# A two-layer graph-attention block: weight columns, first thresholds, evacuations and quantising moved between engines and steps

**Profiler page.** How to read it: one execution, slowest core, us unless ns; L and a number is a source line. 1 busy time by engine, 2 the same in 40 slices (tenths; PEclk the granted TensorE clock), 3 DMA queues, 4 the chain that set the end, 5 groups by cost and what they waited for, 6 DMA issues and landing times.

```text
span 608.0 us, 20899 instructions
## 1 busy us (share of the span) xinstructions
PE 568.9 (94%) x9462; PEld 474.7 (78%) x9462; DVE 527.8 (87%) x671; ACT 467.7 (77%) x361; POOL 93.2 (15%) x163
## 2 busy tenths in 40 slices
PE   2799996999989999999999999999899999998997
PEld 2476656999989999999999999999898755543443
DVE  4769899999999999999999999999998799994221
ACT  2769999999999999999999999998910247765000
POOL 2424049302000000000000120000100043340000
PEclk9979998999999999999999999999899999999999
DMA  8948752120201104102101101011007000001122
GB/s 309 363 165 340 282 199 32 73 73 2 72 11 64 72 3 141 67 7 71 64 11 72 54 22 71 26 49 72 3 15 267 2 0 2 2 2 52 70 77 80
DMA packets 16377, 51.04 MB, mean 84 GB/s; under 512 B 5152, under 2 KB 5408, under 8 KB 13216
## 3 DMA queue, kind: packets, MB, share of 16 engines
q1 hardware_dynamic: 15904, 49.70, 22.2%
q10 hardware_dynamic: 384, 0.00, 0.0%
HBM read 45.36 MB, written 4.33 MB: 82 GB/s over the span
## 4 chain that ended last, share of the span: by engine, by line
ACT 33%; DVE 28%; PE 24%; issue 8%; DMA 6%; POOL 1%; ACTq 0%; DVEq 0%; POOLq 0%
ACT region L548 31%; PE bank L1146 9%; DVE region L835 9%; DVE region L827 6%; PE bank L1025 6%; DMA s1row<-s_rows 3%; DVE sums L845 2%; PE bank L1126 2%; DMA region<-in_adj 2%; PE bank L1198 2%; DVE region L972 1%; DVE region L981 1%; DVE lnst L985 1%; DVE vtmp L879 1%; PE bank L1130 1%
## 5 line engine op out<-in xcount | busy, mean ns | idle before, releaser
L1126 PE MATMUL bank<-vparts,region 128*128 128x132 f16 x4096 | 368.1, 222 | 15.5 <-DVE sums L845 7.0
L1126 PEld LDWEIGHTS bank<-vparts,region 128*128 128x128 fp8e4 x4096 | 364.6, 97 | 19.2 <-issue 19.1
L1130 PE MATMUL bank<-vparts,adjT 128*128 128x66 f16 x4096 | 367.4, 193 | 0.6 <-issue 0.6
L1130 PEld LDWEIGHTS bank<-vparts,adjT 128*128 128x128 fp8e4 x4096 | 363.9, 98 | 0.0
L548 ACT ACTIVATE region<-s1row,sharps 128x2048 fp8e4<-128x2048 f32 x180 | 341.8, 1992 | 4.0 <-DMA s1row<-s_rows 4.0
L835 DVE TENSOR_TENSOR region<-region,adjT 128x2048 uint32<-128x2048 uint32 x64 | 146.6, 2290 | 1.4 <-DVE region L827 0.2
L827 DVE TENSOR_SCALAR region<-s1row,negs 128x2048 uint8<-128x2048 f32 x76 | 98.5, 1308 | 0.0
L1146 PE MATMUL bank<-region,adjT 128*128 128x512 f16 x256 | 56.2, 379 | 2.2 <-ACT region L619 2.2
L455 POOL COPY vparts<-wvals 128x64 f16<-128x64 f16 x16 | 15.0, 939 | 248.7 <-PE bank L1130 248.6
L845 DVE TENSOR_REDUCE sums<-bank 128x198 f32<-128x396 f32 x96 | 46.8, 513 | 5.0 <-PE bank L1130 4.9
L1146 PEld LDWEIGHTS bank<-region,adjT 128*128 128x128 fp8e4 x256 | 24.8, 98 | 31.7 <-ACT region L619 2.7
(11 more groups left out here) (140 smaller groups left out, 527.4 us busy)
## 6 DMA issues: line engine op xcount, KB each, us to landing
region<-in_adj SPq DMA_DIRECT2D x8, 2048.0 KB, 9.4
s1row<-s_rows SPq DMA_DIRECT2D x16, 1024.0 KB, 4.9
s1row<-in_x SPq DMA_DIRECT2D x4, 1024.0 KB, 7.2
region<-in_x SPq DMA_DIRECT2D x4, 1024.0 KB, 9.0
out_x<-s1row SPq DMA_DIRECT2D x16, 256.0 KB, 2.0
region<-in_L_gnn_W_seq SPq DMA_DIRECT2D x1, 1024.0 KB, 5.8
vparts<-in_L_gnn_W_out SPq DMA_DIRECT2D x1, 1024.0 KB, 10.8
vparts<-in_L_gnn_weight SPq DMA_DIRECT2D x1, 1024.0 KB, 5.5
```

The costliest lines, as they stand in the source:

```text
L1126: pe.matmul(acc_bank(head, b)[:, q * HC:(q + 1) * HC], masks[:, head % SLOTS, key, tile], vparts[:, head % 2, key, :], start=key == 0 and ...
L1130: ins = pe.matmul(acc_bank(head, b)[:, q * HC + 2 * C:(q + 1) * HC], adjT8[:, key, tile], vparts[:, head % 2, key, 2 * C:HC], start=False, ...
```

**Starting point.**

| what | value |
|---|---|
| time, median of 3 runs (lowest to highest) | 607.23 us (606.11 to 607.78) |
| profiled execution: its own time, its span | 609.79 us, 608.0 us |
| busy: PE, DVE, ACT, POOL | 568.9, 527.8, 467.7, 93.2 us |
| first matmul of the heads; VectorE's last two evacuations | at 97.97 us; at 478.40 us, for 0.77 us |
| PE from 122 to 146 us | 548 matmul records in 24.00 us without idle time; a head has 512 |
| last waits of PE in the heads, 434 to 479 us | 0.7 us for evacuations, 0.6 us for nothing shown |
| PE idle before line 1126 over the span; of it ended by an evacuation (L845) | 15.5; 7.0 us |
| thresholds, L827 x76 and ANDs, L835 x64, in all | 98.5 and 146.6 us |
| ScalarE's last eviction of adjT (L527) | 89.57 us, for 1.93 us |
| GpSimd, weight columns (L443 to L447) | 85.47 to 96.97 us |
| VectorE, three quantising steps (L688, L690, L692), after head 13 | 1.34, 1.23, 1.23 us |

**Computes.**

```python
h = jnp.maximum(_layernorm(x, axis=-1), 0.0)
# layer 0: graph attention, 2048 nodes, 16 heads of 32
seq = (h @ W_seq).reshape(N, H, DH)
scores = leaky_relu(score1[:, :, None] + score2[:, None, :], negative_slope=0.2)
scores = scores + (1.0 - adj)[None, :, :] * MASK_VAL
attn = jax.nn.softmax(scores, axis=-1)
hidden = jnp.einsum('hij,jhd->ihd', attn, seq).reshape(N, D_IN)
x = x + jax.nn.elu(hidden @ W_out + b_out)
# layer 1: weights quantised to 7 levels, activations to 15, then adj @ support
h = jnp.maximum(_layernorm(x, axis=-1), 0.0)
x = x + _L1_gnn_ref(h, adj, ...)
```

**Change tried.** The weight columns of all heads (`wvals`) were made on GpSimd by five instructions ahead of the first head. Now VectorE makes those of head 0 straight into `vparts` by two small instructions ahead of its staging, and those of all heads by two instructions after head 0; GpSimd goes on copying them into place for heads 1 to 15. ScalarE takes one tile of group 0 and one of group 1 of head 0 instead of none and two; the staging of head 0's last four tiles moves from behind the first AND to behind the second. Of the bank evacuations, banks 0, 1 and 2 come ahead of the second AND (before: 0 and 1) and bank 3 behind it (before: 2), bank 4 ahead of the third (before: 3 and 4) and 5 behind it. The three quantising instructions follow heads 12, 13 and 14, one each, instead of all three following head 13.

```diff
+    QUANTISE_AT = 12
+    EVAC_BEFORE = ([], [0, 1, 2], [4], [])
+    EVAC_BEHIND = ([], [3], [5], [])
-    ACT_FIRST = [0, 2, 3, 3]
+    ACT_FIRST = [1, 1, 3, 3]
...
-            def weight_columns():          # on GpSimd
-                pool.wait_ge(vals_ready, 1)
-                pool.wait_ge(prep_chain, 5)
-                for a in range(2):
-                    pool.tensor_scalar(wvals[:, :, :, 2 * a], expab[:, a], pc("den_c"), None, ALU.mult).then_inc(weights_made, 1)
-                pool.tensor_scalar(expab_den, expab[:], pc("den_c"), None, ALU.mult).then_inc(weights_made, 1)
-                pool.wait_ge(weights_made, 3)
-                for a in range(2):
-                    pool.tensor_tensor(wvals[:, :, :, 2 * a + 1], expab_den[:, a], wvals[:, :, :, 2 * a], ALU.subtract
-                                       ).then_inc(weights_made, 1)
-            weight_columns()
             for h in range(H):
                 if h >= 2:
                     pool.wait_ge(mask_free, (h - 1) * UG)
-                pool.tensor_copy(weights[:, h % 2, :, :, DH], wvals[:, :, h, :]).then_inc(weights_in, 1)
+                if h == 1:
+                    pool.wait_ge(weights_made, 2)
+                if h:
+                    pool.tensor_copy(weights[:, h % 2, :, :, DH], wvals[:, :, h, :]).then_inc(weights_in, 1)
...
-            first = list(act_tiles(0, 1))
+            first = list(act_tiles(0, 0))
...
+            def first_weights():           # on VectorE
+                out = weights[:, 0, :, :, DH].rearrange("p t (a l) -> p a t l", a=2)
+                dve.tensor_scalar(out[:, :, :, 0], expab[:, :, :, 0], pc("den_c"), None, ALU.mult).then_inc(first_high, 1)
+                dve.wait_ge(first_high, 1)
+                dve.scalar_tensor_tensor(out[:, :, :, 1], expab[:, :, :, 0], pc("den_c"), out[:, :, :, 0],
+                                         ALU.mult, ALU.subtract).then_inc(weights_in, 1)
+
+            def weight_columns():
+                out = wvals[:].rearrange("p t h (a l) -> p a t h l", a=2)
+                dve.tensor_scalar(out[:, :, :, :, 0], expab[:], pc("den_c"), None, ALU.mult).then_inc(weights_made, 1)
+                dve.wait_ge(weights_made, 1)
+                dve.scalar_tensor_tensor(out[:, :, :, :, 1], expab[:], pc("den_c"), out[:, :, :, :, 0],
+                                         ALU.mult, ALU.subtract).then_inc(weights_made, 1)
...
+            first_weights()
             stage_values(0, slice(0, MOST))
...
-                    if h and g in (1, 2):
-                        for b in (3 * g - 3, 3 * g - 2):
+                    if h:
+                        for b in EVAC_BEFORE[g]:
                             evacuate(h - 1, b)
                     adjacency(h, g)
-                    if h and g in (1, 2):
-                        evacuate(h - 1, 3 * g - 1)
-                    if h == 0 and g == 0:
+                    if h:
+                        for b in EVAC_BEHIND[g]:
+                            evacuate(h - 1, b)
+                    if h == 0 and g == 1:
                         dve.wait_ge(seqp_ready, NT)
                         dve.wait_ge(seq_done, NT)
                         stage_values(0, slice(MOST, NT))
                 if h:
                     combine(h - 1, slice(0, NT))
+                else:
+                    weight_columns()
...
-                if h == 13:
-                    quantise_weights()
+                if QUANTISE_AT <= h < QUANTISE_AT + 3:
+                    quantise_weights(h - QUANTISE_AT)
```

More of the change, by code:

```diff
@@ L178, in gat_block_kernel @@
         tvals = comb[:].rearrange("p t c -> p (t c)")[:, 2 * DH:2 * DH + NT * H].rearrange("p (t h) -> p t h", t=NT)
-        expab_den = s12[:].rearrange("p t k -> p (t k)").rearrange("p (a t h) -> p a t h", a=2, t=NT)
         arow = comb[:].rearrange("p t c -> p (t c)")[:, 0:2 * DH].rearrange("p (a d) -> p a d", a=2)
@@ L243, in gat_block_kernel @@
             "crs crq cnm h2_ready qb_ready qTp_ready qT_ready supp_ready us_ready us_up sup_ready")
-        fin_full, fin_done = sems(
-            "fin_full fin_done")
+        fin_full, fin_done, first_high = sems(
+            "fin_full fin_done first_high")
         x_in = [ctx.enter_context(nc.semaphore(f"x_in{b}")) for b in range(2)]
@@ L436, in _ @@
             pool.partition_all_reduce(gmaxes[:], maxes[:], P, RMAX).then_inc(gmax_ready, 1)
-            def weight_columns():
-                pool.wait_ge(vals_ready, 1)
-                pool.wait_ge(prep_chain, 5)
-                for a in range(2):
-                    pool.tensor_scalar(wvals[:, :, :, 2 * a], expab[:, a], pc("den_c"), None, ALU.mult).then_inc(weights_made, 1)
-                pool.tensor_scalar(expab_den, expab[:], pc("den_c"), None, ALU.mult).then_inc(weights_made, 1)
-                pool.wait_ge(weights_made, 3)
-                for a in range(2):
-                    pool.tensor_tensor(wvals[:, :, :, 2 * a + 1], expab_den[:, a], wvals[:, :, :, 2 * a], ALU.subtract
-                                       ).then_inc(weights_made, 1)
-                pool.wait_ge(weights_made, 5)
-            weight_columns()
             for h in range(H):
@@ L683, in split_score_columns, with quantise_weights @@
                                          ALU.mult, ALU.subtract).then_inc(wa_ready, 1)
[L685 to L692, removed]
+            def quantise_weights(step):
+                if step == 0:
+                    dve.wait_ge(w1_scale_ready, 1)
+                    dve.tensor_scalar(wstage, wstage, pc("w1_nmean"), pc("w1_scale"), ALU.add, ALU.mult).then_inc(w1_chain, 1)
+                elif step == 1:
+                    dve.wait_ge(w1_chain, 1)
+                    dve.tensor_scalar(wstage, wstage, -WGT_LEVELS, WGT_LEVELS, ALU.max, ALU.min).then_inc(w1_chain, 1)
+                else:
+                    dve.wait_ge(w1_chain, 2)
+                    dve.tensor_scalar(wqflat, wstage, MAGIC, -MAGIC, ALU.add, ALU.add).then_inc(wq_ready, 1)
             def statistics(t):
```

**Effect.** The edit hardly moved the run time (+0.37%).

The changed kernel takes 608.92 us (median of 8 runs, 608.17 to 609.99); the kernel before takes 606.3 us in 8 runs beside it (605.2 to 607.78). The ratio is 1.0037, 95% interval 1.0019 to 1.0054: 2.2 us slower, from 1.2 to 3.3.

A forecast was written before the change was run, and what follows sets the result against it. Two paths were taken to set the head loop's end: VectorE's own sum and TensorE's matmuls behind the last AND. Gains of 1.2 + 0.6, about 1.9 us, gave 605.3 us, range 602.6 to 607.6.

The forecast's parts named there:

- thresholds get cheaper without GpSimd's columns beside them: Ahead of the first AND, VectorE's thresholds cost about 1.24 us instead of 1.59, since GpSimd is quiet.
- TensorE starts earlier: At the start of the heads, TensorE starts near 94 us, 4 us earlier, no longer waiting for GpSimd's weight columns.
- this lead isn't kept: At head boundaries, TensorE loses its 4 us lead waiting for ANDs, as VectorE is the slower engine.
- VectorE's sum up to head 1: VectorE's work around head 0: 2.4 us less, 1.2 more, 0.3 less, about 1.3 more; some 0.3 us less in all.
- TensorE's start of head 15: TensorE's last head can start at 452.6 us instead of about 453.8, giving 1.2 us of the gain.
- Bank 2 emptied ahead of the AND saves most of 0.7 us: In head 15, emptying bank 2 before the AND saves most of TensorE's 0.7 us of evacuation waits; counted as 0.6.
- That quantising costs as much in three parts as in one: Quantising in the late heads costs the same when split, its last part still ahead of head 15's group 0 AND.
- the parts soften TensorE's waits: Splitting the quantising should soften TensorE's 2.3 us wait and clock drop before head 14.
- The gain within the last head, 0.6 us: In head 15, fewer evacuation waits of TensorE give 0.6 us of the about 1.9 us total gain.
- The strongest way to the other side: TensorE waits over 2 us at the last head boundaries, half clock costs 1.7 us twice, plus new stalls: about 609.3 us.

The follow-up runs named there:

- parts at head 0 alone: Changed kernel with evacuation order and quantising put back, leaving first weights, columns on VectorE, ScalarE's tile split and moved staging; 608.25 us, 1.0016 to the kernel before.
- evacuations and quantising alone: Kernel before with the new evacuation order and quantising spread on heads 12, 13, 14; head 0 and weight columns as before; 609.14 us, ratio 1.0031.

**Why the prediction was wrong.**

Forecast were 605.3 us, with 602.6 to 607.6, and a gain; measured were 608.92 us, with a loss of 2.2 us (1.2 to 3.3). That it ends slower had been given a chance of 0.10.

**The main cause.** VectorE bounds the 16 heads, and the change made its way longer, by 1.26 us from ScalarE's last eviction of adjT to the last AND (374.28 to 375.54 us). The last matmul of the heads followed 1.33 us later than before. In the heads VectorE waited for no other engine but once, 1.34 us for ScalarE, so its own instructions and that wait are all of it. This is how much longer each stretch of VectorE's way took than before, in us, in the changed kernel and in two kernels with half of the change each:

| stretch of VectorE's way | whole change | parts at head 0 alone | evacuations and quantising alone |
|---|---|---|---|
| to the end of head 1's first AND | +1.29 | +1.31 | -0.12 |
| ... of head 2's first AND | -0.37 | -0.37 | +0.48 |
| ... of head 12's last AND | +0.61 | +0.02 | +0.84 |
| ... of head 15's last AND | -0.27 | +0.02 | -0.25 |
| together | +1.26 | +0.98 | +0.95 |

So most of the loss, 1.29 us, arises in head 0, and the slow thresholds of the middle heads (below) add 0.61 us. The halves don't add up, since in head 1 the new order of the evacuations costs 0.48 us behind the old head 0 and nothing behind the new one. The 0.37 us are no merit of the change: a trace of the kernel before with most of the final product left out, in which VectorE came to head 1 later and didn't wait there for a bank, has them too.

**That thresholds get cheaper without GpSimd's columns beside them, and that TensorE starts earlier, was right.** Thresholds ahead of the first AND took 1.22 us, forecast were 1.24. The first AND came 2.31 us earlier against the last eviction, forecast 2.4; TensorE's first matmul came 3.5 us earlier, forecast 4.

**That this lead isn't kept was right too**: TensorE's waits for ANDs grew from 3.6 to 13.5 us.

**The step that failed is VectorE's sum up to head 1, put at "some 0.3 us less"** (its terms, 2.4 less, 1.2 more, 0.3 less and 1.3 more, make 0.2 less). It was 1.29 us more. Two terms were short, by 2.0 us together, and one was better than forecast:
- The two instructions for the columns of all heads were put at 1.3 us. They took 2.01 us (0.80 and 1.37 us, overlapping a little). Both write every fourth half-word, and the second also reads `wvals` back; which of these makes it dear, no run separates. With both left out, head 1's first AND came 2.07 us earlier, the last AND only 0.92 us, as VectorE then waited 2.5 us for ScalarE instead of 1.3.
- The wait for ScalarE was missing. VectorE began the fourth AND of head 0 after 1.34 us of idle time. In either kernel ScalarE computes the last 7 of its 8 masks of head 0 without a pause, from 2.25 us behind its last eviction of adjT on, so that AND couldn't move ahead by as much as VectorE's own work allowed: of the 2.31 us lead, 0.5 us was left behind it.
- The staging of head 0's last tiles and of head 1 became 0.9 us shorter, forecast were 0.3.

**The second step that failed is TensorE's start of head 15, put 1.2 us earlier.** I had worked out from the end of the heads that this head began about 453.8 us. In the trace it began at 453.25 us, 0.38 us behind the end of its first AND, and in the changed kernel 0.15 us behind it. So 0.23 us was all that an earlier start could give; the rest of the 1.2 us would have had to come from VectorE, whose AND ended 1.26 us later instead of 0.4 us earlier.

**"Bank 2 emptied ahead of the AND saves most of 0.7 us" was right on TensorE and wrong in its bill.** The waits for evacuations are gone (7.0 us of them before). But I took a new order of VectorE's work for free, and it isn't, on two counts. A TensorE that ends heads at another moment against VectorE's schedule also releases GpSimd's copy at another moment: 7 thresholds ran into one and took 1.49 us instead of 1.28, before it were 4. That is 3 more, or about 0.6 us. With the copies left out of the changed kernel all 7 were quick again and the path to the last AND shortened by 1.48 us, 7 times 0.21. And with the new order on the old head 0, VectorE stood 0.66 us in head 1 for banks not yet full. The Trainium skill, in "SBUF — State Buffer", section "Who interferes with whom", says that VectorE and GpSimd share a port pair that one of them holds for a whole instruction, that an elementwise instruction with two on-chip inputs contends with a GpSimd read, and that a tensor_scalar in a two-port mode contends too. The trace agrees in kind: the copy beside an AND takes 2.14 us, and the threshold behind it 0.21 us longer.

**That quantising costs as much in three parts as in one** was nearly right: its instructions take 3.8 us either way, and the way from head 12's last AND on became some 0.3 us shorter. That the parts soften TensorE's waits was not: one of 2.3 us before head 14 became one of 2.1 us before head 13, again with the clock at the lower level behind it, and one of 1.85 us at head 15.

**The gain within the last head, 0.6 us, was met by a new stall.** From its first AND on the head took 25.90 us, before 25.83: the 0.65 us of evacuation waits went, and TensorE stood 1.70 us for nothing that the profile shows, against 0.64 before.

**The strongest way to the other side, as I named it,** was TensorE waiting over 2 us at the last boundaries at half clock. The wait at head 15 was 1.85 us and its head ran at full clock, so this wasn't the way. That longer waits of TensorE aren't what lengthens the heads is shown by the changed kernel without GpSimd's copies: 14.3 us of waits for ANDs, and its last matmul of the heads 1.2 us earlier than in the changed kernel.

**What stays open** is the rest of the measured 2.2 us. The traces of the two whole kernels show 1.3 us up to the end of the heads, which is just inside the interval (1.2 to 3.3); those of the two kernels with most of the final product left out show 1.0 us. The changed kernel's final product ran part of the way at half clock in its trace (0.66 from 555 to 560 us), 1.9 us longer, and the traces of before did not. Nor did those of the changed kernel without the column instructions or without the copies, while those of both halves did. But with most of that product left out of both kernels the medians still differed by 2.1 us, uncertain by some 1.5 us. Whether there is more than the 1.3 us, and where, isn't shown.

**What to carry to other kernels.**

Where one engine is busy all the time, sum its instructions between the first and the last event that others wait for. Take the price of each instruction from one of the same shape, and ask of every step that moves ahead who else has to be ready: here the engine next in line, ScalarE, took back 1.3 us of a 2.3 us lead. An earlier start of an engine that isn't the bound gave nothing here by itself and shifted what that engine releases. Read the start of a stage from the trace and don't work it out from its end. For a change of some tenths of a per cent, compare traces from a common event on, not by their spans, and take a second trace to see how far that measure moves by itself.

**What the runs showed of the hardware.**

- Over VectorE's 374 us in the heads, two traces of the kernel before agree to 0.01 us (374.28 and 374.29). Traces of the two kernels with most of the final product left out, which are the same up to the end of the heads, differ from those of the whole ones by 0.30 and 0.22 us (374.58, and 375.76 against 375.54). The times of the kernel before spread over more than 2 us.
- A 128x64 copy on GpSimd, 0.5 us of work, costs the saturated VectorE 0.21 us when it is released during an AND (11 of 11 cases in the two kernels), and nothing that shows when it starts later within a threshold. This is the kernel before, the copy starting 0.53 us into a threshold:

```profile
215.43 1.07 POOL L455 COPY vparts<-wvals 128x64 f16<-128x64 f16 x1 [22.65 <-PE bank L1130]
```

```profile
214.90 1.28 DVE L827 TENSOR_SCALAR region<-s1row,negs 128x2048 uint8<-128x2048 f32 x1
```

- TensorE's clock fell to the lower level in different places in traces of nearly the same kernels, in the first stage or in the final product, and these stretches were 4.0 and 1.9 us longer with it. The Trainium skill, in "TensorE: Matmul & The Clock Gate", section "What's actually happening", says that the stretch at the lower level varies from run to run of one kernel. The traces agree: the first stage of the kernel before ran at 0.66 from 30 to 40 us in two traces, and at 1.00 in that of the same kernel with most of the final product left out. How often each happens, the times alone don't tell.
- In the last head TensorE stood still without a shown reason for 1.17 and 0.53 us after the change, 0.64 us before. The 1.17 and the 0.64 us fall in the stretch in which 4 MB of x come in at 380 to 400 GB/s (449 to 462 us after, 455 to 467 before); the 0.53 us, at 463 us, come when that load is over. That TensorE fetches instructions late behind this transfer is only a guess; no run took the transfer away.
